# Storing clipped rows in the gates' stage for the attention to gather, and scattering seven tiles at a time

**Profile.** How to read it: one execution, slowest core, us unless ns; L and a number is a source line. 1 busy time by engine, 2 the same in 40 slices (tenths; PEclk the granted TensorE clock), 3 DMA queues, 4 the chain that set the end, 5 groups by cost and what they waited for, 6 DMA issues and landing times. The chain is left out here.

```text
span 4504.2 us, 81739 instructions
## 1 busy us (share of the span) xinstructions
PE 3464.8 (77%) x16704; PEld 2398.3 (53%) x16704; DVE 3286.3 (73%) x12234; ACT 1923.5 (43%) x4228; POOL 2684.7 (60%) x3536
## 2 busy tenths in 40 slices
PE   4665466999767999956796888899999968854443
PEld 2332234888434999933584555555555545544443
DVE  8776675888433888857676888779999988864443
ACT  5776234888333333323331333356666656620000
POOL 0566574222575655577556777567777767636666
PEclk9898798999898999989997888899999989986666
DMA  0332122555222555522495333243444421123333
GB/s 14 97 92 64 44 51 71 164 164 164 69 52 72 187 191 189 185 57 51 158 339 173 109 105 104 74 122 121 122 122 122 122 84 51 48 46 54 54 52 35
DMA packets 370965, 472.27 MB, mean 105 GB/s; under 512 B 114270, under 2 KB 194568, under 8 KB 370774
## 3 DMA queue, kind: packets, MB, share of 16 engines
q1 hardware_dynamic: 242296, 277.66, 21.0%
q0 software_dynamic: 72128, 90.82, 9.7%
q10 hardware_dynamic: 56448, 102.79, 6.4%
HBM read 353.44 MB, written 117.58 MB: 105 GB/s over the span
## 5 line engine op out<-in xcount | busy, mean ns | idle before, releaser
L1026 POOL COPY nodes_cut<-sums_by_node 128x128 f32 x1568 | 481.4, 348 | 484.0 <-PE nodes_psK L1037 399.5
L936 PE MATMUL edges_psS<-edges_own,edges_x 128*128 128x512 f32 (+3 forms) x1176 | 404.5, 494 | 290.1 <-issue 123.9
L936 PEld LDWEIGHTS edges_psS<-edges_own,edges_x 128*128 128x128 f32 x1176 | 236.6, 211 | 549.5 <-issue 444.1
L1539 POOL DMA_INDIRECT edges_x<-x,edges_ends x392 | 373.9, 954 | 135.0 <-issue 119.2
L2191 POOL DMA_INDIRECT out<-attend_sum_sums,attend_sum_to x196 | 309.3, 1578 | 187.9 <-DMA out<-attend_sum_sums,attend_sum_to 114.0
L258 PE MATMUL attend_sum_psS<-attend_sum_msg,attend_sum_eq 128*128 128x128 f32 x980 | 210.7, 406 | 267.7 <-DVE attend_sum_msg L2156 267.7
L1250 PE MATMUL nodes_psP<-nodes_weights,nodes_hT 128*128 128x256 f32 x1568 | 373.5, 381 | 0.0
L258 PEld LDWEIGHTS attend_sum_psS<-attend_sum_msg,attend_sum_eq 128*128 128x128 f32 x980 | 198.8, 312 | 280.0 <-DVE attend_sum_msg L2156 215.2
L714 POOL DMA_INDIRECT sorted_records<-spread_records,spread_to x196 | 191.9, 979 | 239.6 <-DVE spread_to L647 184.1
L1051 PE MATMUL nodes_psP<-nodes_sum_rows,nodes_place 128*128 128x128 f32 x2352 | 331.7, 284 | 0.0
L1046 ACT ACTIVATE nodes_sum_rows<-nodes_psK 128x512 f32<-128x512 f32 x392 | 232.9, 594 | 193.0 <-PE nodes_psK L1037 190.5
(11 more groups left out here) (288 smaller groups left out, 9307.0 us busy)
## 6 DMA issues: line engine op xcount, KB each, us to landing
nodes_rank_row<-rank_rows SPq DMA_DIRECT2D x392, 128.0 KB
x<-nodes_new ACTq DMA_DIRECT2D x196, 256.0 KB, 4.4
nodes_x<-x SPq DMA_DIRECT2D x196, 256.0 KB, 4.3
h<-nodes_h ACTq DMA_DIRECT2D x98, 256.0 KB, 2.8
nodes_x<-h SPq DMA_DIRECT2D x98, 256.0 KB
edges_all_x<-x SPq DMA_DIRECT2D x98, 256.0 KB, 3.0
nodes_res<-x SPq DMA_DIRECT2D x98, 256.0 KB, 4.2
out<-nodes_new ACTq DMA_DIRECT2D x98, 256.0 KB, 4.6
```

Source lines behind the costliest of these rows:

```text
L936: i = pe.matmul(psS[:, s % 2, 0:w], x[:, s, j, :], own[:, s % 2, j, 0:w], start=j == T - 1, stop=j == 0)
L1026: i = nc.gpsimd.tensor_copy(self.cut[:, s % 2, j * P:(j + 1) * P], self.so.sums[:, bass.ds(at, P)])
L1539: pool.indirect_dma_start(x[:, s, j, :], None, table, at).then_inc(gathered[s], 16)
```

**Starting point.**

| what | value |
|---|---|
| median of three runs | 4506.94 us |
| span of the profiled execution | 4504.2 us |
| PE (TensorE) busy | 3464.8 us, 77% |
| DVE (VectorE) busy | 3286.3 us, 73% |
| POOL (GpSimd) busy | 2684.7 us, 60% |
| ACT (ScalarE) busy | 1923.5 us, 43% |
| first gather of the attention issued | at 3701.36 us |
| first scatter issued | at 4016.54 us |
| DMA moved | 472.27 MB, mean 105 GB/s |

**Reference program.**

```python
z = jax.nn.sigmoid(hx @ W_z + b_z)
r = jax.nn.sigmoid(hx @ W_r + b_r)
h_tilde = jnp.tanh(jnp.concatenate([r * node_feats, agg], axis=-1) @ W_h + b_h)
x = x + (1.0 - z) * node_feats + z * h_tilde
...
h = jnp.maximum(_layernorm(x, axis=-1), 0.0)      # (x - m) / sqrt(v + eps), clipped at 0
h = h @ W
h_src = h[src]
h_dst = h[dst]
edge_e = h_src @ a[:d_out] + h_dst @ a[d_out:]
attention = jax.nn.softmax(edge_e, axis=0)
msgs = attention[:, None] * h_dst
out = jax.ops.segment_sum(msgs, src, num_segments=n_nodes)
x = x + out
```

**Patch.** The gates' stage writes mean and variance beside the clipped rows, in tiles of 130 columns, and stores these rows to a new table `above_rows`. The attention gathers from that table and normalises nothing: the factor 1/sqrt(v + eps) of each row is applied once to all logits, and once to all weights. The scatter's stage goes by 28 batches of seven tiles in place of 49 groups of four.

```diff
-PAD_ROW = N + GW
+TB = 7
+BW = P * TB
+PAD_ROW = N + BW
...
+AW = D + 2
...
-def block_at(batch, b, a=0):
-    return (b * (b + 1) // 2 + a) * P
-def unite(nc, sh, chain, batch, eq, row, key, keyf, count, way, junk):
-    size = block_at(batch, batch)
+def block_at(j, n):
...
+    return j * (n + 1) // 2 * P
...
+def unite(nc, sh, chain, eq, row, key, keyf, count, way, junk):
...
+    for j in range(TB):
+        at = block_at(j, j)
+        last = nc.vector.tensor_scalar(eq[:, at:at + (j + 1) * P], row[:, 0:(j + 1) * P], keyf[:, j:j + 1], None, ALU.is_equal)
     chain.done(last)
     chain.done(nc.vector.tensor_tensor(way, sh.spare[:, :], keyf, ALU.subtract))
-    for j in range(T):
-        b = j % batch
-        at = j // batch * size + block_at(batch, b)
-        last = nc.vector.tensor_tensor_reduce(
-            junk[:, j, 0:(b + 1) * P], eq[:, at:at + (b + 1) * P], sh.before[:, (T - 1 - b) * P:GW],
-            1.0, 0.0, ALU.mult, ALU.add, count[:, j:j + 1])
+    for j in range(TB):
+        at, w = block_at(j, j), (j + 1) * P
+        last = nc.vector.tensor_tensor_reduce(junk[:, at:at + w], eq[:, at:at + w], sh.before[:, BW - w:BW],
+                                              1.0, 0.0, ALU.mult, ALU.add, count[:, j:j + 1])
...
+def batch_sums(pe, out, eq, msg):
+    for a in range(TB):
+        for b in range(a, TB):
+            at = block_at(b, b) + a * P
+            last = pe.matmul(out(a), eq[:, at:at + P], msg[:, b, :], start=(b == a), stop=(b == TB - 1))
...
+        above = ph.sb("above_mean", [P, H, T, AW])
...
+            for first in range(NG * GW, PAD_ROW + 1, P):
+                rows = min(P, PAD_ROW + 1 - first)
+                sp.dma_start(out[first:first + rows, :], sh.zeros[0:rows, 0:D]).then_inc(spare_cleared, 16)
...
+            def keep_above(g, s, k, back):
+                sp.wait_ge(above_ready, g + 1)
+                rows = above_rows[bass.ds(g * GW, GW), :].rearrange("(p j) d -> p (j d)", j=T)
+                sp.dma_start(rows, above[:, s % H, :, :].rearrange("p j d -> p (j d)")).then_inc(above_kept[s % H], 16)
+            over_groups(sp, NG, (load, 0), (load_res, 4), (keep_above, 8), ring=R)
+            for s in range(H):
+                sp.wait_ge(above_kept[s], 16 * -(-(NG - s) // H))
+            sp.wait_ge(spare_cleared, 16 * -(-(PAD_ROW + 1 - NG * GW) // P))
...
+                if back >= H:
+                    wait_apart(dve, above_kept[s % H], turns(k, s) * 16, passed)
                 wait_apart(dve, counted, g + 1, passed)
                 for j in range(T):
-                    i = nc.vector.bn_aggr(mv[:, s % 2, j, :], stats[:, s % 2, j, :])
+                    i = nc.vector.bn_aggr(above[:, s % H, j, D:AW], stats[:, s % 2, j, :])
...
-                nc.vector.tensor_scalar(minus[:, s % 2, :], mv[:, s % 2, :, 0], -1.0, None, ALU.mult).then_inc(centred, 1)
-                nc.vector.tensor_copy(variance[:, bass.ds(g * T, T)], mv[:, s % 2, :, 1]).then_inc(centred, 1)
+                nc.vector.tensor_scalar(minus[:, s % 2, :], above[:, s % H, :, D], -1.0, None, ALU.mult).then_inc(centred, 1)
+                nc.vector.tensor_copy(variance[:, bass.ds(g * T, T)], above[:, s % H, :, D + 1]).then_inc(centred, 1)
...
-                nc.vector.tensor_tensor(weighted[:, :, :], tiled(above[:, s % 2, :]), by, ALU.mult).then_inc(weighed, 1)
+                nc.vector.tensor_tensor(weighted[:, :, :], above[:, s % H, :, 0:D], by, ALU.mult).then_inc(weighed, 1)
...
+                    i = nc.scalar.activation(above[:, s % H, j, 0:D], new[:, s % H, c], ACT.Relu, bias=minus[:, s % 2, j:j + 1])
...
-                        pool.indirect_dma_start(x[:, s, j, :], None, table, at).then_inc(gathered[s], 16)
+                        pool.indirect_dma_start(x[:, s, j, :], None, above_rows, at).then_inc(gathered[s], 16)
...
-                def count(g, s, k, back):
-                    dve.wait_ge(gathered[s], (k + 1) * 64)
-                    if back == R:
-                        dve.wait_ge(measured, g - R + 1)
-                    for j in range(T):
-                        i = nc.vector.bn_stats(stats[:, s, j, :], x[:, s, j, :])
-                    i.then_inc(counted, 1)
-                def measure(g, s, k, back):
-                    wait_apart(dve, counted, g + 1, passed)
-                    for j in range(T):
-                        i = nc.vector.bn_aggr(mv[:, s, j, :], stats[:, s, j, :])
-                    i.then_inc(measured, 1)
-                def invert(g, s, k, back):
-                    dve.wait_ge(root_ready, g + 1)
-                    nc.vector.reciprocal(rstd[:, s, :], rstd[:, s, :]).then_inc(inverted, 1)
-                def centre(g, s, k, back):
-                    dve.wait_ge(inverted, g + 1)
-                    nc.vector.scalar_tensor_tensor(minus[:, s, :], mv[:, s, :, 0], -1.0, rstd[:, s, :],
-                                                   ALU.mult, ALU.mult).then_inc(factors_ready, 1)
...
+                def note_spread(g, s, k, back):
+                    wait_apart(dve, gathered[s], (k + 1) * 64, passed)
+                    nc.vector.tensor_copy(spread[:, bass.ds(g * T, T)], x[:, s, :, D + 1]).then_inc(noted_spread, 1)
                 choose, mark, note = find.vector_parts(nc, dve)
-                over_groups(dve, EG, (invert, 1), mark, (centre, 1), choose, (count, 0), note, (measure, 0))
+                over_groups(dve, EG, mark, choose, (note_spread, 1), note)
+                dve.wait_ge(rooted, 1)
+                nc.vector.reciprocal(spread[:, :], spread[:, :]).then_inc(logits_set, 1)
+                dve.wait_ge(scores_kept, EG)
+                dve.wait_ge(logits_set, 1)
+                nc.vector.tensor_tensor(logit[:, :], logit[:, :], spread[:, :], ALU.mult).then_inc(logits_set, 1)
                 dve.wait_ge(find.noted, EG)
-                dve.wait_ge(scores_kept, EG)
+                dve.wait_ge(logits_set, 2)
                 nc.vector.tensor_tensor(logit[:, :], logit[:, :], find.result[:, :], ALU.add).then_inc(logits_set, 1)
-                dve.wait_ge(logits_set, 1)
+                dve.wait_ge(logits_set, 3)
...
-                def take_root(g, s, k, back):
-                    act.wait_ge(measured, g + 1)
-                    nc.scalar.activation(rstd[:, s, :], mv[:, s, :, 1], ACT.Sqrt, bias=sh.eps[:, :]).then_inc(root_ready, 1)
-                def normalise(g, s, k, back):
-                    act.wait_ge(factors_ready, g + 1)
-                    for j in range(T):
-                        i = nc.scalar.activation(x[:, s, j, :], x[:, s, j, :], ACT.Relu, scale=rstd[:, s, j:j + 1],
-                                                 bias=minus[:, s, j:j + 1])
-                    i.then_inc(normed, 1)
...
+                over_groups(act, EG, (keep_values, 3), (transposed, 1), *find.scalar_parts(nc, act))
+                act.wait_ge(noted_spread, EG)
+                nc.scalar.activation(spread[:, :], spread[:, :], ACT.Sqrt, bias=sh.eps[:, :]).then_inc(rooted, 1)
...
+                nc.vector.scalar_tensor_tensor(weight[:, :], weight[:, :], inverse[:, 0:1], spread[:, :], ALU.mult, ALU.mult
...
+            key, row = ph.sb("keys", [P, ET], I32), ph.sb("key_row", [P, R, BW], I32)
+            msg, sums = ph.sb("msg", [P, R, TB, D]), ph.sb("sums", [P, R, TB * D])
+            eq, junk = ph.sb("eq", [P, 2, block_at(TB, TB)]), ph.sb("junk", [P, block_at(TB, TB)])
+            keyf, count, way = ph.sb("keyf", [P, R, TB]), ph.sb("count", [P, TB]), ph.sb("way", [P, R, TB])
+            to = ph.sb("to", [P, R, TB], I32)
+            psS = ph.ps("psS", [P, 2, 2 * GW])
...
+                    sp.dma_start(row[:, s, :], flat[:, bass.ds(g * BW, BW)].to_broadcast([P, BW])).then_inc(loaded[s], 16)
+                over_groups(sp, NB, (load, 0))
...
+                    unite(nc, sh, unites, eq[:, s % 2], row[:, s], key[:, bass.ds(g * TB, TB)], keyf[:, s], count, way[:, s], junk)
                 def messages(g, s, k, back):
                     if back == R:
-                        dve.wait_ge(landed, (g - R + 1) * 64)
+                        dve.wait_ge(landed, (g - R + 1) * 16 * TB)
                     nc.vector.tensor_tensor(to[:, s, :], way[:, s, :], keyf[:, s, :], ALU.add).then_inc(msg_ready, 1)
-                    for j in range(T):
-                        i = nc.vector.tensor_scalar(msg[:, s, j, :], values[:, bass.ds(g, 1), j * D:(j + 1) * D].rearrange("p o d -> p (o d)"),
-                                                    weight[:, bass.ds(g * T + j, 1)], None, ALU.mult)
+                    for j in range(TB):
+                        at = bass.ds(g * TB + j, 1)
+                        i = nc.vector.tensor_scalar(msg[:, s, j, :], tiles[:, at, :].rearrange("p o d -> p (o d)"),
+                                                    weight[:, at], None, ALU.mult)
                     i.then_inc(msg_ready, 1)
-                over_groups(dve, EG, (unite_edges, 0), (messages, 0))
```

(119 more changed lines are left out.)

19 lines of the change are left out of this document (removed).

**Forecast.** VectorE and TensorE were taken to bound the gates, the lookup-choice ring the gathering, GpSimd the scatter. The terms 3 - 50 + 14 + 2 gave 31 us less: 4476 us, range 4452 to 4498.

**After the run.** About level: a run takes 0.37% less time than it did.

The changed kernel takes 4493.21 us (median of 7 runs, 4487.72 to 4495.40) against 4508.85 us for the kernel before on the same chip (7 runs): ratio 0.9963, 95% interval 0.9952 to 0.9975. That is 15.6 us less.

The account below looks back on a forecast made before the run.

Parts of the forecast that it names:

- The gates' stage: Gates' stage, VectorE and TensorE full: nothing added to either, only a store per group on the DMA engines; its wait +3 us.
- The gathering: Attention's gathering: lookup and choice alternate at 5.42 us per group, unchanged; fill and drain's perhaps 3 us is spent again afterwards.
- The landing waits: Scatter, on GpSimd: seven tiles leave 27 waits for landings, 21 fewer at 2.4 us each, 50 us less.
- Slower issues beside a busier VectorE: Scatter: GpSimd's issues become slower beside a busier VectorE, 2 us more.
- The first batch: Scatter's start: first cast to first scatter, not overlapped, grows from 11.2 us to about 25, +14 us.
- The other engines stay below the batch's time: Scatter: TensorE needs 12.2 us and VectorE at most 13.3 us per batch, both below the batch's 15.6 us.
- The strongest way to the other side: Gates' stage: new store, its 130-wide rows and wait lengthen each of 98 groups by 0.4 us, +39 us, about 4512 us.

**Why the prediction was right in its direction and its size was off by half.**

**The main cause of the outcome.** The kernel became 15.6 us faster mainly because the scatter waits for a landing 27 times in place of 45: 69.6 us in place of 114.0 us, 44.4 us less on GpSimd, which sets the stage's pace. Most of it was given back: the short gaps that take the place of waits cost 5.5 us, the same 196 scatter issues took 325.5 us in place of 309.3 us, and the first batch, with nothing to overlap it, put the first scatter 11.6 us later. The removed norm adds about 5 us of gain at the ends of the gathering. With seven tiles alone the kernel took 11.0 us less (ratio 0.9977, interval 0.9968 to 0.9987); with the store and the gathering of stored rows alone 5.0 us less (0.9989, 0.9980 to 0.9999). With one wait for landings added inside each of the 28 batches of the changed kernel it took 51.7 us more than that kernel (one run), so these waits do carry the price. Against the forecast sum two terms gave less gain than expected, the landing waits by 10 us and the slower issues by 14 us, and two gave more, the gathering by 5 us and the first batch by 2.4 us; the time stayed inside the range, near its upper end of 4498 us, partly because these errors cancelled.

**The gates' stage** (full VectorE and TensorE, only a store beside them: +3 us). It is 3.7 us longer. With the store and gathering alone it was 1.0 us longer, with seven tiles alone 2.0 us: the larger part is the four more clears of spare rows, which the queue issues ahead of the first loads. In the changed kernel the first load leaves the queue 1.1 us after VectorE's first copy, before the change 0.8 us ahead of it, and the first rows are normalised 2.0 us later. The forecast had no term for the clears; that its 3 us for the wait on the store came close to the sum was luck.

**The gathering** (the pace is set by the ring from lookup to choice to lookup, so the removed norm gives nothing there; fill and drain about 3 us, spent again on the root and the product at the end). The ring is the loop in which TensorE's lookup in the table of scores waits for VectorE's choice from the group before, and the choice for the lookup. It was read rightly: its median turn is 5.43 us before and after, although VectorE was busy for 162 us in place of 232 us in the 293 us from 3701 us on. The ends were worth more than forecast, with 5.1 us less in all. The first lookup starts 12.3 us after the first gather in place of 22.3 us. The first two turns are longer (7.45 and 6.86 us in place of 5.83 and 5.32 us), so the last choice starts 281.2 us after the first gather in place of 288.1 us. The root, the reciprocal and the product at the end took back 1.9 us.

**The landing waits** (21 fewer at 2.4 us, 50 us less). This term is where 10 of the missing us went. First, it priced a wait that goes at its full length, but a short gap of 0.30 us takes its place, as between any two issues, and the short gaps grew by 5.5 us. Second, the trace before has 45 landing waits at 48 batch ends, of 2.53 us each, because three of the four long pauses of GpSimd (3.2 to 3.3 us, see below) fell on batch ends and hid a landing; in the changed kernel all four fall inside batches. So 18 waits went, not 21. Landing waits, short gaps and pauses together gave 40.0 us.

**Slower issues beside a busier VectorE** (2 us). This is the mis-sized term: it measured 16.2 us. The forecast named slower issues but did not work out their size, and it put them down to how busy VectorE is; what counts is the length of the one operation that runs when an issue starts. Ahead of each scatter VectorE compares the keys of a batch and then counts, tile by tile, the earlier rows with the same key; both operations are as wide as all tiles up to theirs. The trace of the kernel before could have shown the size: 10 of its 196 issues took over 2 us, and each of them began beside the count of 512 columns. An issue that starts inside a count with more than 0.13 us left takes 1.55 us plus what the count has left, less about 0.13 us: 0.24 us left gave 1.66, 0.51 gave 1.93, 0.61 gave 2.03 to 2.04, 0.91 gave 2.33. Where 0.12 us was left the issue took 1.55 us. (The first issue of the kernel before does not fit: 0.22 us left, 1.88 us.) With seven tiles the counts reach 896 columns and 1.09 us. Issues starting inside a count exceeded 1.55 us by 18.3 us in all (5.5 before), those starting inside a compare by 3.4 us (nothing before). With each count cut into pieces of 128 columns the mean issue fell from 1.661 to 1.590 us, none took over 1.91 us, and the kernel took 4481.66 us, 11.6 us less, though VectorE did more work. Of the 7.8 us of excess left there, 4.3 us are beside the compares, which were left wide, and 2.9 us beside the pieces, at most 0.11 us each. That wide compares hold an issue in the same way was not tested by a run.

The page SBUF — State Buffer of the Trainium skill, section "SBUF: two separate sides", describes a port pair that VectorE and GpSimd share under an exclusive lock, taken also by a VectorE operation with two inputs in SBUF when the GpSimd operation reads SBUF, and held for the whole instruction. By that rule the trace agrees in part: the counts have two inputs in SBUF, the issue reads its row numbers there, and an issue is held to the end of the count it meets (2.33 us for 0.91 us left). But a running issue and the counts that begin beside it do not hold each other: the issue of 1.66 us at 4208.17 us passes beside two counts that begin while it runs, and counts of 512 columns that began inside an issue took 0.69 us like the others. That the port is what holds the issue is the page's account and not shown by a run here; what the runs show is that shortening the counts shortens the issues.

**The first batch** (+14 us, from 11.2 to about 25 us). From the first cast to the first scatter it is 20.8 us in place of 11.2 us, 9.6 us more where 14 were forecast. Another 2.1 us that had no term come ahead of the cast, where the wider row of keys is loaded; so the total of 11.6 us is closer to the forecast than its parts. The bound of 2.8 times VectorE's work was too high: operations on one tile each grow only from four to seven, and wide ones take less than their width suggests (a compare of 128 columns 0.29 us, one of 896 columns 0.68 us).

**The other engines stay below the batch's time** (TensorE 12.2 us, VectorE at most 13.3 us, against 15.6 us). These are the times of a batch of seven tiles. Right: in 100 us of the changed scatter TensorE is busy for 52 us and VectorE for 57 us while GpSimd is at 70.

**The strongest way to the other side** (each gate group 0.4 us longer, +39 us) did not happen: 3.7 us over 98 groups is under 0.04 us each, and the store's part of it about 0.01 us.

**What to carry to other kernels.**

Where an engine issues transfers and waits for them to land at the end of each batch, the price of a batch end is the wait less the ordinary gap that takes its place, times the waits that the trace counts, not times the batches. Before a VectorE operation that runs beside GpSimd's issues is widened, look at the longest single issue in the trace and at what ran at its start: here the length of one VectorE operation mattered, not VectorE's load, and cutting it into more, shorter ones made the kernel faster at a higher busy share. Work taken from beside the ring of two engines turned into idle time of one of them here; only fill and drain gave something back.

**What the runs showed of the hardware that was not expected.**

An indirect DMA's issue on GpSimd took 1.55 us where it started beside neither a count nor a compare, and grew with the rest of the counting operation running at its start, up to 2.33 us; a count that started at the same moment or later did not lengthen it, and counts of 512 columns that began inside an issue kept their 0.69 us.

GpSimd paused 2.1 to 4.1 us at the same four of the 196 issues, the 61st, 114th, 121st and 181st, in all six kernels, with four or seven tiles to a batch. The profile calls it "issue", and what it is stays open. In the changed kernel one stands like this, in mid-batch:

```profile
4283.19 1.55 POOL L2176 DMA_INDIRECT out<-attend_sum_sums,attend_sum_to  x1 [2.59 <-DMA out<-attend_sum_sums,attend_sum_to]
...
4288.39 1.80 POOL L2176 DMA_INDIRECT out<-attend_sum_sums,attend_sum_to  x1 [3.65 <-issue]
```

A wait for the landing of the last of several scatters took 2.5 to 2.6 us of idle time in the mean whether three, four or seven were issued before it. The page DMA: Bandwidth & Descriptors of the Trainium skill, section "Anatomy of one DMA — SWDGE (gpsimd) path", puts the fixed cost of a transfer near 2 us, most of it the receipt that the last write has landed; the trace agrees in kind, with 2.53 us a wait before and 2.58 us after.
